# Two-layer CIN kernel: six instead of three first blocks of layer 0 contracted natively, the loop begun at block 5

### What is the reference?

```python
def cin(x, weights, biases):                    # x: B=512, F=32, D=64
    hidden, finals = x, []
    for i, (w, b) in enumerate(zip(weights, biases)):    # w0: 128 x 1024, w1: 128 x 2048
        z = einsum('bhd,bfd->bhfd', hidden, x).reshape(B, -1, D)
        y = relu(einsum('bcd,oc->bod', z, w) + b[None, :, None])
        if i == 0:
            hidden, direct = y[:, :64], y[:, 64:]
        else:
            direct = y
        finals.append(direct)
    return concatenate(finals, axis=1).sum(-1)
```

### What was edited?

Layer 0 of blocks 3, 4 and 5 is contracted natively as well. The unrolled start becomes two blocks longer and the unrolled end two shorter; the loop keeps its six trips of eight blocks. A native block from 3 on waits for layer 1's ReLU to free its PSUM bank, as the split blocks do.

```diff
-NATIVE0 = 3
+NATIVE0 = 6
 SQUARES_DVE = 2
 WARM_UP = 6
-FIRST, BODY, TRIPS = 3, 8, 6
+FIRST, BODY, TRIPS = 5, 8, 6
...
                 if n == 2:
                     pe.wait_ge(s_relu0, 1)
+                if n >= 3:
+                    pe.wait_ge(s_relu1, n - 2)
                 for j in range(4):
```

### Where does the old version spend its time?

One profiled execution on the slowest core, in us unless ns is written; L12 is line 12 of the kernel. 1 busy time (PEld: TensorE's weight loads), 2 busy tenths in 40 slices (PEclk: granted clock), 3 DMA queues, 4 the chain that ended last, 5 costly groups with the idle time before them and its releaser, 6 DMA issues.

```text
span 992.8 us, 14653 instructions
## 1 busy us (share of the span) xinstructions
PE 956.9 (96%) x3648; PEld 687.2 (69%) x3648; DVE 915.5 (92%) x594; ACT 831.8 (84%) x1811; POOL 908.7 (92%) x287
## 2 busy tenths in 40 slices
PE   4599999999999999999999999999999999999998
PEld 1366777767777677776777677776777777777775
DVE  2679999989999899999999899998999999999997
ACT  2488888989988899888998898898898988988874
POOL 1499999999999899998999899998999999999932
PEclk8799999999999999999999999999999999999999
DMA  9889888879889798988979888897978979887750
GB/s 259 246 233 291 242 237 261 256 199 284 233 235 264 214 253 252 253 227 241 256 219 275 233 230 257 236 247 237 257 223 254 259 219 262 256 230 222 211 132 11
DMA packets 129777, 233.47 MB, mean 235 GB/s; under 512 B 15352, under 2 KB 16760, under 8 KB 129592
## 3 DMA queue, kind: packets, MB, share of 16 engines
q1 hardware_dynamic: 128344, 231.86, 83.4%
q10 hardware_dynamic: 1376, 1.05, 0.4%
HBM read 161.09 MB, written 0.39 MB: 163 GB/s over the span
## 4 chain that ended last, share of the span: by engine, by line
PE 83%; ACT 3%; POOL 3%; DMA 3%; issue 3%; SPq 2%; DVE 2%; ACTq 0%; POOLq 0%; DVEq 0%
PE y L559 21%; PE y L573 19%; PE y L542 11%; PE y L580 10%; PE y L566 10%; PE y L545 5%; PE y L586 5%; DMA rot<-x_rows 2%; PE y L516 1%; POOL rot L287 1%; ACT unused L368 1%; POOL al L296 1%; ACT bh L383 1%; DMA eo<-rl 1%; DVE zb L482 1%
## 5 line engine op out<-in xcount | busy, mean ns | idle before, releaser
L296 POOL TENSOR_TENSOR al<-za,ah 128x1024 fp32r<-128x1024 f32 x128 | 306.9, 2397 | 41.0 <-ACT ah L389 41.0
L487 DVE TENSOR_TENSOR bl<-zb,bh 128x1024 fp32r<-128x1024 f32 x256 | 300.4, 1215 | 30.8 <-ACT bh L383 30.5
L482 DVE TENSOR_TENSOR zb<-xb,hid 128x2048 f32<-128x2048 f32 x128 | 294.3, 2300 | 20.9 <-DMA hid<-y0r 7.8
L287 POOL TENSOR_TENSOR rot<-x,rot 128x2048 f32<-128x2048 f32 x62 | 286.9, 4627 | 10.8 <-DMA rot<-x_rows 10.8
L482 DVE TENSOR_TENSOR za<-xb,hid 128x2048 f32<-128x2048 f32 x128 | 291.9, 2280 | 0.0
L292 POOL TENSOR_TENSOR sql<-rot,sqh 128x2048 fp32r<-128x2048 f32 x61 | 283.9, 4654 | 0.2
L383 ACT ACTIVATE bh<-zb 128x1024 fp32r<-128x1024 f32 x256 | 246.3, 1013 | 24.4 <-PE y L566 12.6
L573 PE MATMUL y<-za,w1n 128*128 128x512 f32 x512 | 240.6, 592 | 0.0
L559 PE MATMUL y<-bh,w1h 128*128 128x512 f32 x512 | 202.2, 395 | 13.6 <-ACT bh L383 13.4
L559 PE MATMUL y<-bh,w1l 128*128 128x512 f32 x512 | 201.6, 394 | 0.0
L354 ACT ACTIVATE sqh<-rot 128x1024 fp32r<-128x1024 f32 x122 | 122.5, 1053 | 49.0 <-POOL rot L287 48.5
(11 more groups left out here) (39 smaller groups left out, 892.2 us busy)
## 6 DMA issues: line engine op xcount, KB each, us to landing
rot<-x_rows SPq DMA_DIRECT2D x256, 256.0 KB, 4.1
xbs<-x_rows SPq DMA_DIRECT2D x256, 256.0 KB, 5.0
hid<-y0r SPq DMA_DIRECT2D x256, 256.0 KB, 4.2
x<-x_rows SPq DMA_DIRECT2D x64, 256.0 KB, 4.3
eo<-rl SPq DMA_DIRECT2D x32, 128.0 KB, 5.7
xa<-x_rows SPq DMA_DIRECT2D x30, 128.0 KB, 4.7
xm<-x_rows SPq DMA_DIRECT2D x30, 128.0 KB, 4.7
za<-w_tiles SPq DMA_DIRECT2D x1, 1024.0 KB, 11.5
```

Of the source, the lines that this page charges most:

```text
L287: nc.gpsimd.tensor_tensor(rot[:, m % 2], x4[:, m % 2, :].unsqueeze(1).broadcast_to([P, 4, C]), rot[:, m % 2], ALU.mult).then_inc(s_sq, 1)
L296: nc.gpsimd.tensor_tensor(al[:, v // 2], za[:, v // 2, 2:4], ah[:, v // 2], ALU.subtract).then_inc(s_al, 1)
L482: nc.vector.tensor_tensor(to, fields, hid8[:, b % 2], ALU.mult).then_inc(s_m, 1)
L487: nc.vector.tensor_tensor(bl[:, v // 2, k], zb[:, k], bh[:, v // 2, k], ALU.subtract).then_inc(s_bl, 1)
```

### What were the times without the change?

| | us |
|---|---|
| median of 3 runs (lowest, highest) | 995.85 (994.54, 996.06) |
| time of the profiled execution | 994.56 |
| span of its trace | 992.8 |
| TensorE busy (share of the span) | 956.9 (96%) |
| VectorE busy | 915.5 (92%) |
| GpSimd busy | 908.7 (92%) |
| ScalarE busy | 831.8 (84%) |
| mean granted TensorE clock, share of full speed | 0.990 |

### Did it help?

Change in run time: +0.63%.

The change makes the kernel slower: 1001.88 us median (999.75 to 1006.6, 6 runs) against 996.22 us (994.54 to 997.4, 6 runs) on the same chip, a ratio of 1.0063 with a 95% interval of 1.0039 to 1.0087. Its runs also spread wider. The profiled execution took 999.75 us, the fastest of them, so its trace shows less than the median loss.

The account below looks back on a forecast made before the run. TensorE was taken to bound the kernel from about 107 us on, with GpSimd holding it back before. The terms +2.1 + 0.5 - 5.0 = -2.4 us led from 995.85 to about 993.4 us, range 990.5 to 997.5.

Parts of the forecast that it names:

- The float32 matmuls: Layer 0 of three blocks on TensorE: 3.44 us for eight float32 records against 2.75 us split, 2.1 us more in all.
- The waits: TensorE's waits at layer 1's remainders, with later product loads: 0 to 2 us more in all, 0.5 us likeliest.
- The loop's place: At the loop's five returns, `rest_high` no longer stands ahead, so `bh` comes about 1 us earlier each time: 5 us less.
- strongest way to a slower kernel: Return held by something other than ScalarE's arrival; only costs stay, late loads double them: about 999 us; slower overall 0.16.

### Why was the prediction wrong?

The forecast was 993.4 us, faster; measured were 1001.88 us, slower by 5.7 us.

**Main cause.** A native block, whose layer 0 is four float32 matmuls on the products themselves, keeps its product buffer until TensorE has ended its layer 0, where a split block frees it after GpSimd's remainder pass. So the loads for blocks 5 to 7 come late (that of block 6 at 86.1 us instead of 75.1 us), GpSimd stands idle 5.9 us ahead of block 6's square, layer 1's remainder `al` of block 3 comes 3.2 us later, and TensorE waits 1.85 us at 108 us. Then its granted clock falls to the lower level (0.76 on average from 108 to 112 us and 0.81 from 112 to 116 us, where the kernel before had 1.00), which costs 1.7 us more. In kernels without a loop, six native blocks took 991.04 us, three took 988.47 us, and six with the products written to another buffer, so that the loads could start early, took 987.61 us: the late loads cost 3.4 us. Put in alone, without any float32 work, the late loads took the kernel with the moved loop from 998.15 to 1005.33 us, with a wide spread (999.68 to 1009.91 us). The loop's new place is the second cause: moved alone, with three native blocks kept, it took the time from 996.16 to 998.15 us.

**The float32 matmuls: 2.1 us more.** The prediction charged three blocks with the difference between float32 and split matmuls. Right as a term: eight records took 3.43 us where the split took 2.74 us. But it was not what made the kernel slow. With early loads and no loop the six native blocks were no slower than three (987.61 against 988.47 us), and in the one traced run of each TensorE's waits for `al` fell from 2.8 to 1.5 us.

**The waits: 0.5 us more, 2 us at most.** The mechanism was named, loads that start only after layer 0, and the size was wrong: the late loads cost 3.4 us without a loop. The 14 us of GpSimd work that the change removes turned into idle time of GpSimd ahead of the squares of blocks 4, 5 and 6, 4.4, 6.8 and 5.9 us, of which only 2.2 us stood there before. The wait that returned was 1.85 us at one place, and the prediction had no term for the clock behind it. From block 5's closing matmul of layer 0 to block 6's, 15.15 us became 19.51 us, 4.4 us in this one place; about 0.4 us of it is that a closing matmul behind float32 ones shows its start that much early (its record is 0.79 us long instead of 0.39 us, and the next one begins 0.64 us after it instead of 0.23 us). With these two terms alone, 2.1 + 0.5 = 2.6 us, the prediction would have met the 2.6 us that the change costs without a loop, but by luck: the float32 work didn't show there, and the waits cost more than the two together.

**A further wait, not foreseen.** TensorE reached block 2 earlier than the copies of the hidden rows: it waited 1.7 us for `bh`, layer 1's rounded products, at 76.75 us, behind a copy that let VectorE begin at 72.9 us, 1.1 us later than before. The lead that it had by then (block 3's closing matmul at 67.96 us instead of 68.90 us, 0.4 us of it the early start just told) was lost there: block 4's came at 85.27 us instead of 83.90 us, with the float32 work in it.

**The loop's place: 5.0 us less.** This is the step that failed, and it turned the sign: moved alone, the loop cost 2.0 us instead of saving 5.0. The prediction took ScalarE's 2.57 us at each return for a price that begins when ScalarE gets there, so that moving `rest_high`, a piece of 1.04 us that ScalarE does for four blocks at a time, away from the return would bring `bh` 1 us earlier five times. With `rest_high` moved away, ScalarE stood 3.43 us at the first return: over the five returns it is 6.28 to 6.35 us from the start of layer 0's ReLU to the first `bh` with `rest_high` between, and 6.18 to 6.70 us without. So `rest_high` lay inside the return's time and cost nothing. The prediction's strongest way to a slower kernel had the cause right in words: a return held by something else than ScalarE's arrival, with late loads beside it, for which it gave 999 us.

**What the return is.** It belongs to the loop and not to the blocks: unrolled, the kernel before took 988.47 us, 8.7 us less than the 997.15 us of the kernel with the loop measured beside it, and the trace with the loop shows 7.5 us of that over five returns. Its price changes with the code that stands ahead of the loop: about 1.5 us in the kernel before, 1.2 to 2.2 us with the loop at block 5 (once 6.5 us), 2.6 us in the change with the loop at block 7, and 6.5 to 7.8 us in the kernel with early loads and the loop at block 7, which took 1025.74 us with the same code inside the loop. The Trainium skill ("Runtime: NRT & Kernel Launch", section "Instruction fetch mechanics") says that a taken branch whose target is outside the two pages of code then held must wait until the target's page is fetched. The traces agree in that ScalarE stands 2.4 to 6.3 us at the return: in the kernel with the dearest returns it waited for nothing that the trace shows (releaser "issue"), and in the kernel before and in the change the matmuls named as releasers had ended 0.4 to 1.0 us earlier. No run measured a fetch or where the code lay, so both the fetch and the dependence on placement are inferred.

**What stays open.** The start's 2.6 us (without a loop) and the 2.0 us of the loop's place make 4.6 of the 5.7 us measured; the rest is within the intervals. Why the loop's place costs 2.0 us is open. In the trace of the kernel with the loop moved alone, the returns cost only 0.9 us more than before, while its median is 2.0 us higher: its trace is of a run below the median (996.33 us), and where the slower runs lose the rest was not seen. The change's own trace, its fastest run, lost 0.4 us at the returns and 4.8 us in the start. Two traces of slow runs show a further place: with the late loads alone (1009.91 us) and with early loads and the loop at block 5 (1003.57 us) GpSimd stood 6.6 and 3.7 us waiting for the products of block 9, TensorE waited 1.9 us for `al` near 158 us, and blocks 8 to 10 took 5.5 and 3.1 us over three times 14.66 us. Whether the change's slower runs lose time there was not seen.

### What carries over to other kernels?

When work is taken off an engine that is not the last to end, ask what its end used to release: here the remainder pass also freed a buffer, and without it the buffer waited for a later engine. A wait of TensorE can cost more than its length, when matmuls behind it run at the lower clock. A loop's return has a cost of its own, which here changed with the code ahead of the loop: before a change that shifts the loop is judged, compare unrolled versions, in which only the work differs.

### What did the runs show that was not expected?

- Unrolling all 64 blocks makes the kernel before faster by 0.9% (ratio 0.9909, 0.9891 to 0.9928), 8.7 us; the five returns of 1.5 us each make 7.5 us of it.
- With the loop at block 7, an edit of the start alone (early loads) raised a return from 2.6 to about 7 us, and the kernel from 1004.82 to 1025.74 us, with the code inside the loop unchanged.
- Not each wait lowers the clock: the kernel before waited 1.34 us for `al` at 91.5 us and kept a granted clock of 1.00, the change waited 1.85 us before 109.85 us and fell to 0.76 in the stretch from 108 to 112 us. The length of the wait alone doesn't decide: with the late loads alone TensorE waited 1.88 us before 158.57 us and kept 1.00.
